# Expert stages: low-rank left products and right factors filled with zeros to 128 contracted rows instead of 33

## The chip, the cores and the metric

The kernel runs on one core of a Trainium2 chip. A core has TensorE (PE in the profile, with its weight loads as PEld), VectorE (DVE), ScalarE (ACT), GpSimd (POOL) and the queue of SyncE (SP), which issues DMAs. The metric is the time of one execution on the device, in microseconds. Before the change it is 5894.83 us, the median of three runs (5894.81, 5894.83 and 5903.06). The numbers of the trace come from one further, profiled execution.

## What is computed

An array x of 2 x 2048 rows of 256 values goes through four residual blocks, each on the layer-normed x: a causal attention of 16 heads with a linear position bias, an expert block, a hyperbolic attention of 16 heads, and the same expert block once more. The change touches the expert block alone. Cut to that, the reference is:

```python
x = hidden_states.reshape(-1, d_in)                  # 4096 rows of 256
scores = softmax(x @ gate_w.T)                       # 8 experts
weights, idx = top_k(scores, 2)
base = x @ W_lin.T + b_lin
t = einsum('nd,nkdr->nkr', x, left[idx])             # rank 4 for each expert
out_k = einsum('nkr,nkro->nko', t, right[idx])
lora = sum(weights[..., None] * out_k, axis=1)
return base + lora
```

The kernel takes all 8 experts at once: eight experts of rank 4 make 32 left products for each row, those of the six experts not chosen are multiplied by zero, and a 33rd column of ones brings in the bias `b_lin`.

## The kernel before

The four blocks are four stages, one after the other, with a barrier between them: `stage_attn_a`, `stage_ffn` as ffn0, `stage_attn_b`, `stage_ffn` as ffn1. Everything in a stage is ordered by hand: each engine has its own list, and semaphores tie the lists together. x stays in SBUF as `X`, 32 tiles of 128 rows.

An expert stage has two halves. In the first, for each of the 32 tiles, DVE normalizes (line 106), PE transposes the tile (line 302, two transposes) and multiplies it with the joint weight of 256 + 8 + 32 columns (line 311), DVE adds the 256 base columns to `X` (line 186), and ACT copies the 40 others to `raw` (line 270). Between these, DVE chooses the two best experts (`choose`, in five parts, for 16 tiles at a time) and writes the weighted left products to `tl` (line 232), 32 values for each row, beside which stands the column of ones that POOL wrote at the start of the stage (line 169).

In the second half PE takes the tiles in eight groups of four. `left(q)` transposes the four pieces of `tl` (line 322): the piece of 128 rows x 33 columns is the stationary operand and the identity is streamed, so 33 partitions x 512 come out in PSUM. ACT copies them to `tlT` (line 290). `right(q)` multiplies each of the four pieces, 33 contracted rows, with the right factors `ra` of 33 x 256 (line 332; a float32 product is two instructions, so eight for a group). DVE adds each pair of results to `X` (line 250, 16 in a stage), and in ffn0 takes the sums for the next norm behind it (line 77, two for each addition). In ffn1 SP sends each group of four tiles out (line 162). `ps_lora` has six banks, so PE can be at most six additions ahead of DVE. At the start of a stage DVE turns the sums into mean and deviation (lines 85 to 96, on all 32 tiles at once), with a square root on ACT (line 102) in the middle.

The weights of the expert block are loaded by `Experts.load`: for ffn0 behind the other loads of the first stage, for ffn1 at the start of that stage itself (lines 61 and 62). PE's list of an expert stage begins with a wait for these loads.

Of the kernel before, what the change touches and what calls it, by code (L numbers as in the profile page):

```python
# [10 lines left out]
F32 = mybir.dt.float32  # L11
# [7 lines left out]
P = 128  # L19
BATCH, SEQ, D = 2, 2048, 256  # L20
TB = SEQ // P
NT = BATCH * TB
KC = D // P
LN_EPS = 1e-5
BANK = 512


E, R = 8, 4
# [22 lines left out]
class Experts:  # L51


    def __init__(self, nc, env, ctx, name, w_cat, right_aug):
        self.nc, self.w_cat, self.right_aug = nc, w_cat, right_aug
        self.wc = ctx.enter_context(nc.sbuf_tensor(f"{name}_wc", [P, KC, NB_OUT], F32))
        self.ra = ctx.enter_context(nc.sbuf_tensor(f"{name}_ra", [E * R + 1, D], F32))
        self.loaded = env.ctx.enter_context(nc.semaphore(f"{name}_loaded"))

    def load(self, sp):  # L60
        sp.dma_start(self.wc[:, :, :], self.w_cat.rearrange("(c p) n -> p c n", p=P)).then_inc(self.loaded, 16)
        sp.dma_start(self.ra[:, :], self.right_aug).then_inc(self.loaded, 16)


class Norm:
# [44 lines left out]
def stage_ffn(nc, env, name, experts, norm, after=None, out=None):  # L110
# [3 lines left out]
    RA = ER + 1  # L114
# [3 lines left out]
    with ExitStack() as ctx:  # L118
        def sb(n, shape, dt=F32):
            return ctx.enter_context(nc.sbuf_tensor(f"{name}_{n}", shape, dt))  # L120

        def sem(n):
            return env.ctx.enter_context(nc.semaphore(f"{name}_{n}"))
# [5 lines left out]
        raw = sb("raw", [P, NT, E + ER])  # L129
        prob, rest, hit, first, second = (sb(n, [P, NT, E]) for n in ("prob", "rest", "hit", "first", "second"))  # L130
        row = sb("row", [P, 4, NT])
        tl = sb("tl", [P, NT, RA])
        tlT = sb("tlT", [RA, 2, 4 * P])
        rank_done, ones_done = sem("rank_done"), sem("ones_done")
        xn_done, xT_done, xT_copied = sem("xn_done"), sem("xT_done"), sem("xT_copied")
        joint_done, base_added, raw_copied = sem("joint_done"), sem("base_added"), sem("raw_copied")
# [9 lines left out]
            return env.psum[:, (2 + t % 4) * BANK + a:(2 + t % 4) * BANK + b]  # L146

        def ps_tlT(q):
            return env.psum[0:RA, q % 2 * BANK:(q % 2 + 1) * BANK]

        def ps_lora(n):

# [11 lines left out]

        @block.gpsimd
        def _(pool):
            for j in range(E):
                pool.memset(rank[:, j:j + 1], float(E - j)).then_inc(rank_done, 1)
            pool.memset(tl[:, :, ER:RA], 1.0).then_inc(ones_done, 1)

        @block.vector
        def _(dve):
# [119 lines left out]
        @block.tensor  # L292
        def _(pe):
            pe.wait_ge(experts.loaded, 32)

            def transpose_x(t):
                pe.wait_ge(xn_done, t + 1)

                if t >= 2:
                    pe.wait_ge(xT_copied, t - 1)  # L300
                for c in range(KC):
                    last = nc.tensor.transpose(ps_xT(t)[:, c * P:(c + 1) * P], xn[:, t % 4, c * P:(c + 1) * P], env.ident[:, :])  # L302
                last.then_inc(xT_done, 1)

            def joint(t):
                pe.wait_ge(xT_copied, t + 1)
                if t >= 4:
                    pe.wait_ge(base_added, t - 3)
                    pe.wait_ge(raw_copied, t - 3)
                for c in range(KC):  # L310
                    last = nc.tensor.matmul(ps_joint(t, 0, NB_OUT), xnT[:, t % 4, c * P:(c + 1) * P], wc[:, c, :],  # L311
                                            start=(c == 0), stop=(c == KC - 1))
                last.then_inc(joint_done, 1)

            def left(q):

                if q % (NQ // 2) == 0:
                    pe.wait_ge(tl_done, q // (NQ // 2) + 1)
                if q >= 2:
                    pe.wait_ge(tlT_copied, q - 1)  # L320
                for i in range(4):
                    last = nc.tensor.transpose(ps_tlT(q)[:, i * P:(i + 1) * P], tl[:, q * 4 + i, :], env.ident[:, :])  # L322
                last.then_inc(tlT_done, 1)

            def right(q):
                pe.wait_ge(tlT_copied, q + 1)
                for h in range(2):
                    n = 2 * q + h
                    if n >= NL:
                        pe.wait_ge(x_added, n - NL + 1)  # L330
                    for i in range(2):
                        last = nc.tensor.matmul(ps_lora(n)[:, i * D:(i + 1) * D],  # L332
                                                tlT[:, q % 2, (2 * h + i) * P:(2 * h + i + 1) * P], ra[:, :],
                                                start=True, stop=True, skip_group_check=True)
                    last.then_inc(lora_done, 1)

            for t in range(2):
                transpose_x(t)
            for t in range(NT):
                joint(t)  # L340
                if t + 2 < NT:
                    transpose_x(t + 2)

            pe.wait_ge(base_added, NT)
            pe.wait_ge(raw_copied, NT)
            pe.wait_ge(ones_done, 1)
            left(0)
            for q in range(NQ):
                if q + 1 < NQ and (q + 1) % (NQ // 2):
                    left(q + 1)  # L350
                right(q)
                if q + 1 < NQ and (q + 1) % (NQ // 2) == 0:
                    left(q + 1)
# [11 lines left out]
def stage_attn_a(nc, env, x, norm, after, experts, wqk, wv, wo, bo, slopes):  # L365
# [75 lines left out]
    with ExitStack() as ctx:  # L441
        def sb(n, shape, dt=F32):
            return ctx.enter_context(nc.sbuf_tensor(f"a_{n}", shape, dt))
# [144 lines left out]

        @block.gpsimd
        def _(pool):  # L590
            pool.memset(env.ident[:, :], 0.0).then_inc(ident_step, 1)
            pool.memset(env.ident_bf[:, :], 0.0).then_inc(ident_step, 1)
            pool.memset(env.ln_eps[:, :], LN_EPS).then_inc(ident_step, 1)
            pool.wait_ge(ident_step, 3)
            for m in (env.ident, env.ident_bf):
                pool.affine_select(out=m[:, :], in_=m[:, :], compare_op=ALU.not_equal, fill=1.0, base=0,
                                   pattern=[[-1, P]], channel_multiplier=1).then_inc(ident_step, 1)

            pool.iota(ahead[:, :], pattern=[[-1, SEQ]], base=SEQ - P, channel_multiplier=0,
                      allow_small_or_imprecise_dtypes=True).then_inc(ahead_done, 1)  # L600
            pool.wait_ge(ahead_done, 1)
            pool.affine_select(out=ahead[:, SEQ - P:SEQ], in_=ahead[:, SEQ - P:SEQ], compare_op=ALU.is_ge, fill=-BEYOND,
                               base=0, pattern=[[-1, P]], channel_multiplier=1).then_inc(ahead_done, 1)
            pool.wait_ge(bo_loaded, 16)
            for b in range(BATCH):
                for q in range(NX):

                    pool.wait_ge(xn_done, b * TB + 4 * q + 4)
                    xq = env.X[:, b * TB + 4 * q:b * TB + 4 * q + 4, :]
                    nc.gpsimd.tensor_tensor(xq, xq, bo_sb[:, :].unsqueeze(1).to_broadcast([P, 4, D]), ALU.add  # L610
                                            ).then_inc(bo_added, 1)
# [1228 lines left out]
```

## Time and profile before

| | |
|---|---|
| median of the runs | 5894.83 us (5894.81 to 5903.06) |
| the profiled execution | 5902.13 us |
| its span, first to last instruction | 5900.3 us |
| mean granted TensorE clock | 0.801 of 2.4 GHz |
| PE busy | 4364.9 us, 74% |
| DVE busy | 4660.2 us, 79% |
| ACT busy | 4513.9 us, 77% |
| POOL busy | 1432.0 us, 24% |

How to read it: busy times are sums over all stages, and say little on one of them. Times in the rows are microseconds from the start of the span. ffn0 lies at about 2288 to 2370 us and ffn1 at about 5818 to 5900 us, so the two expert stages are some 165 us of the 5900. A granted clock of 1.00 is 2.4 GHz and 0.50 is 1.2 GHz. Matmuls are pipelined and their ends are modelled, so the distance from start to start says more than a duration.

### The profile page before, as it was taken

The numbers are of one execution on the slowest core, as the hardware profiler recorded it, in microseconds if no ns is written. First come the engines' busy times: TensorE is split into PE (matmuls) and PEld (weight loads), VectorE is DVE, ScalarE is ACT, GpSimd is POOL, SyncE is SP. The second block draws the span as 40 slices with busy tenths as digits, with TensorE's granted clock in tenths as the row PEclk, the third lists the DMA queues.
The fourth block names the chain that finished last, engine by engine and source line by source line (L and its number), as shares of the span: only waits on it lengthen the run. The fifth ranks groups of instructions, "written<-read, shape, count | busy, mean of one in ns | idle before, by whom it ended". The sixth has DMA issues, their size and how long they took to land. (4 is left out here: it accounts for less than half of the span.)

```text
span 5900.3 us, 69208 instructions
## 1 busy us (share of the span) xinstructions
PE 4364.9 (74%) x22020; PEld 1837.5 (31%) x22020; DVE 4660.2 (79%) x7142; ACT 4513.9 (77%) x3668; POOL 1432.0 (24%) x1259
## 2 busy tenths in 40 slices
PE   8999999999999999546655665665565655655657
PEld 4555555555555556311111011111010111110105
DVE  7666666766666666589989899999998999998966
ACT  4555555555555554339999999999999999999993
POOL 0000000000000000234444444444444444444420
PEclk9999999999999998766666666666666667666667
DMA  1000000000000000169898989898989898989891
GB/s 39 5 5 5 5 7 7 5 5 6 5 5 5 5 2 1 34 171 192 182 193 182 193 182 193 182 193 182 193 182 194 182 193 182 194 182 194 180 197 62
DMA packets 149381, 637.99 MB, mean 108 GB/s; under 512 B 32662, under 2 KB 74840, under 8 KB 79064
## 3 DMA queue, kind: packets, MB, share of 16 engines
q0 software_dynamic: 73728, 536.90, 45.5%
q1 hardware_dynamic: 75224, 95.82, 4.8%
q8 instruction: 213, 3.49, 0.2%
q14 instruction: 216, 1.77, 0.1%
HBM read 69.46 MB, written 26.35 MB: 16 GB/s over the span
## 5 line engine op out<-in xcount | busy, mean ns | idle before, releaser
L1715 PE MATMUL psum<-b_qT,b_kT 126*128 126x512 bf16 x2048 | 921.8, 552 | 1116.0 <-DVE b_tiles L1445 1109.8
L1445 DVE SCALAR_TENSOR_TENSOR b_tiles<-b_ra_rep,b_cap,psum 128x1024 f32<-128x1024 f32 x1024 | 1263.0, 1274 | 281.9 <-DMA b_tiles<-b_tiles 182.1
L668 DVE CUSTOM_DVE_ANT_0 a_srow<-psum,a_bias 128x512 f32<-128x512 f32 (+3 forms) x1280 | 725.6, 607 | 494.2 <-PE psum L849 491.1
L727 ACT ACTIVATE a_pT<-psum 128x512 f32<-128x512 f32 (+3 forms) x1056 | 511.9, 527 | 657.2 <-PE psum L861 656.9
L1715 PEld LDWEIGHTS psum<-b_qT,b_kT 126*128 126x128 bf16 x2048 | 136.4, 108 | 2054.2 <-DVE b_tiles L1445 1882.7
L1452 DVE TENSOR_SCALAR b_tiles<-b_tiles 128x2048 f32<-128x2048 f32 x512 | 682.5, 1333 | 4.3
L861 PE MATMUL psum<-ident,a_srow 128*128 128x128 f32 x4352 | 625.6, 280 | 70.5 <-DVE a_pT L541 32.9
L1728 PE MATMUL psum<-b_tiles,b_v_aug 128*32 128x512 f32 x2736 | 592.0, 957 | 99.7 <-ACT b_tiles L1626 99.7
L1626 ACT ACTIVATE b_tiles<-b_tiles,b_sc 128x4096 f32<-128x4096 f32 x171 | 650.1, 3802 | 5.7
L1618 ACT ACTIVATE b_tiles<-b_tiles 128x4096 f32<-128x4096 f32 x171 | 613.3, 3610 | 35.4 <-DVE b_tiles L1088 34.5
L1295 POOL DMA_DIRECT2D b_tiles<-b_tiles x342 | 355.0, 1229 | 1172.9 <-ACT b_tiles L1618 1169.9
L745 ACT ACTIVATE a_srow<-a_srow,a_nmax 128x1536 f32<-128x1536 f32 (+15 forms) x512 | 610.4, 1197 | 23.1 <-DVE a_nmax L674 21.2
L849 PE MATMUL psum<-a_k,a_q 64*128 64x512 f32 (+3 forms) x2560 | 623.5, 572 | 0.0
L1624 ACT ACTIVATE b_tiles<-b_tiles 128x4096 f32<-128x4096 f32 x171 | 617.2, 3609 | 0.9
L1088 DVE TENSOR_TENSOR b_tiles<-b_tiles 128x2048 f32<-128x2048 f32 x258 | 590.3, 2288 | 0.0
L861 PEld LDWEIGHTS psum<-ident,a_srow 128*128 128x128 f32 x4352 | 475.0, 141 | 321.2 <-issue 151.9
L879 PE MATMUL psum<-a_pT,a_v 128*64 128x256 f32 (+1 forms) x4608 | 541.3, 374 | 14.7 <-ACT a_pT L727 10.8
L647 DVE TENSOR_SCALAR a_srow<-a_srow,a_zinv 128x1536 f32<-128x1536 f32 (+15 forms) x512 | 404.8, 791 | 18.2
L879 PEld LDWEIGHTS psum<-a_pT,a_v 128*64 128x64 f32 x4608 | 311.8, 136 | 284.6 <-issue 172.3
L1728 PE MATMUL psum<-X,b_v_aug 128*32 128x512 f32 x1360 | 288.6, 939 | 58.8 <-ACT X L1626 58.8
L1088 POOL TENSOR_TENSOR b_tiles<-b_tiles 128x2048 f32<-128x2048 f32 x84 | 319.7, 3806 | 44.2 <-DVE b_tiles L1452 44.0
L1626 ACT ACTIVATE X<-X,b_sc 128x4096 f32<-128x4096 f32 x85 | 323.2, 3802 | 2.8
(215 smaller groups left out, 5338.8 us busy)
## 6 DMA issues: line engine op xcount, KB each, us to landing
b_tiles<-b_tiles POOLq DMA_DIRECT2D x342, 1024.0 KB, 12.9
X<-b_tiles POOLq DMA_DIRECT2D x170, 1024.0 KB, 13.2
b_ra_rep<-ra_scratch SPq DMA_DIRECT2D x32, 1024.0 KB, 13.8
row_scratch<-b_tiles SPq DMA_DIRECT2D x6, 2048.0 KB, 13.9
b_qk_raw<-row_scratch SPq DMA_DIRECT2D x31, 288.0 KB, 8.8
X<-in_x_dram SPq DMA_DIRECT2D x8, 512.0 KB, 6.6
a_wqk<-in_wqk_dram SPq DMA_DIRECT2D x32, 128.0 KB, 2.6
x_scratch<-X SPq DMA_DIRECT2D x4, 1024.0 KB, 10.6
```

The costliest lines, as they stand in the source:

```text
L668: nc.vector.tensor_tensor_reduce(out=srow[:, n % ROWS, h, a:z], in0=bank(c % 2 * 2 + h, 0, z - a), in1=bias[:, h, off + a:off + z], scale= ...
L849: nc.tensor.matmul(bank(c % 2 * 2 + h, 0, z - a), q_sb[rows(h), tiles[n] * P:(tiles[n] + 1) * P], k_sb[rows(h), a:z], start=True, stop=Tru ...
L861: last = nc.tensor.transpose(bank(T_BANKS[e % 3], (jt - a) * P, (jt - a + 1) * P), srow[:, n % ROWS, h, jt * P:(jt + 1) * P], env.ident[:, :])
L879: last = nc.tensor.matmul(bank(6, lo, IB)[rows(h), :], v_sb[:, jt, rows(h)], pT[:, h, jt, lo:IB], start=(jt == 0), stop=(jt == 2 * ib + 1) ...
L1088: engine.tensor_tensor(y_slot(c), a, a, ALU.mult).then_inc(S["sq_" + name], 1)
L1445: nc.vector.scalar_tensor_tensor(out=a[:, s * HALF:(s + 1) * HALF], in0=ra_rep[:, j, s * HALF:(s + 1) * HALF], scalar=cap[:, j, k:k + 1], ...
L1452: nc.vector.tensor_scalar(a, a, 1.0, 1.0 + GUARD, ALU.add, ALU.max).then_inc(S["a_ready"], 1)
L1618: nc.scalar.activation(y, y, ACT.Sqrt, bias=-1.0).then_inc(S["root_done"], 1)
L1624: nc.scalar.activation(y, y, ACT.Ln).then_inc(S["ln_done"], 1)
L1626: nc.scalar.activation(y, y, ACT.Exp, bias=col(SHIFT), scale=col(NEG_S)).then_inc(S["w_done"], 1)
L1715: last = nc.tensor.matmul(half_ps(s)[:, i * BANK:(i + 1) * BANK], kT[:, j, k * P:(k + 1) * P], qT[:, j, cs], start=True, stop=True)
L1728: last = nc.tensor.matmul(bank(4 + j)[32 * i:32 * i + 32, :], v_aug[:, j, k, :], y_slot(c)[:, i * BANK:(i + 1) * BANK], start=(k == 0), st ...
```

## The change

`ra` gets 128 partitions instead of 33, and a new method `zero` lets POOL fill it with zeros before the DMA writes its first 33 partitions. SP waits for that before the two loads. `tl` gets 128 columns for each tile instead of 33, POOL fills columns 33 to 127 with zeros at the start of each expert stage, and `tlT` and its place in PSUM get 128 partitions. The transposes then load 128 x 128 instead of 128 x 33, ACT copies 128 x 512 instead of 33 x 512, and the products contract 128 rows instead of 33. What is computed is the same. PE waits for both fills before the first transpose of `tl`.

```diff
@@ class Experts
-        self.ra = ctx.enter_context(nc.sbuf_tensor(f"{name}_ra", [E * R + 1, D], F32))
+        self.ra = ctx.enter_context(nc.sbuf_tensor(f"{name}_ra", [P, D], F32))
+        self.zeroed = env.ctx.enter_context(nc.semaphore(f"{name}_zeroed"))
...
+    def zero(self):
+
+        self.nc.gpsimd.memset(self.ra[:, :], 0.0).then_inc(self.zeroed, 1)
+
     def load(self, sp):
+        sp.wait_ge(self.zeroed, 1)
         sp.dma_start(self.wc[:, :, :], self.w_cat.rearrange("(c p) n -> p c n", p=P)).then_inc(self.loaded, 16)
-        sp.dma_start(self.ra[:, :], self.right_aug).then_inc(self.loaded, 16)
+        sp.dma_start(self.ra[0:E * R + 1, :], self.right_aug).then_inc(self.loaded, 16)
@@ stage_ffn
-        tl = sb("tl", [P, NT, RA])
-        tlT = sb("tlT", [RA, 2, 4 * P])
+        tl = sb("tl", [P, NT, P])
+        tlT = sb("tlT", [P, 2, 4 * P])
...
-            return env.psum[0:RA, q % 2 * BANK:(q % 2 + 1) * BANK]
+            return env.psum[:, q % 2 * BANK:(q % 2 + 1) * BANK]
...
         def _(pool):
+            if out is not None:
+                experts.zero()
             for j in range(E):
                 pool.memset(rank[:, j:j + 1], float(E - j)).then_inc(rank_done, 1)
+
             pool.memset(tl[:, :, ER:RA], 1.0).then_inc(ones_done, 1)
+            pool.memset(tl[:, :, RA:P], 0.0).then_inc(ones_done, 1)
...
-            pe.wait_ge(ones_done, 1)
+            pe.wait_ge(ones_done, 2)
@@ stage_attn_a
         @block.gpsimd
         def _(pool):
+            experts.zero()
             pool.memset(env.ident[:, :], 0.0).then_inc(ident_step, 1)
```

On POOL, the start of ffn1 before (the eight small ones fill `rank`, the one of 128 x 32 the column of ones in `tl`):

```order
L168 MEMSET ffn_rank 128x1 x8
L169 MEMSET ffn_tl 128x32
```

and in the changed kernel:

```order
L63 MEMSET experts_ra 128x256
L176 MEMSET ffn_rank 128x1 x8
L178 MEMSET ffn_tl 128x32
L179 MEMSET ffn_tl 128x32x95
```

One fill of 256 elements for each partition now stands ahead of the others, and one of 32 x 95 = 3040 behind them. ffn0 has the last alone; the fill of its `ra` stands at the head of POOL's list of the whole program, ahead of the identity.

On SP, the loads at the start of ffn1 before:

```order
L61 DMA experts_wc<-in_w_cat_dram 128x2x296
L62 DMA experts_ra<-in_right_aug_dram 33x256
```

and in the changed kernel:

```order
L67 DMA experts_wc<-in_w_cat_dram 128x2x296 [waits experts1_zeroed]
L68 DMA experts_ra<-in_right_aug_dram 33x256
```

The load of the joint weight, which PE needs first, is queued behind the fill of `ra` too. On PE nothing moves: the list keeps its length and order, and only the sizes of the transposes change.

## Rows read from the trace of the kernel before

**Rows 1.** The chain of waits, end of ffn1: start, duration, what, with instruction count.
```profile
5889.14 7.14 PE psum L332 x16
...
5896.30 0.69 DVE X L250
```
**Rows 2.** Busy time by stretch: stretch, its length, engines' busy us, clock, DMA, GB/s.
```profile
2292.00:2294.00 2.00, 2.00 (x5) 1.27 (x5) 0.00 (x0) 0.07 (x1) 0.00 (x0) 0.50 0.00 0
...
2296.00:2330.00 34.00, 33.66 (x166) 25.48 (x166) 24.65 (x73) 16.57 (x57) 0.00 (x0) 1.00 0.00 1
2340.00:2368.00 28.00, 28.00 (x73) 19.35 (x72) 21.00 (x45) 2.96 (x5) 0.00 (x0) 0.50 0.00 1
...
5870.00:5896.00 26.00, 26.00 (x68) 17.94 (x66) 10.45 (x16) 2.96 (x5) 0.00 (x0) 0.50 0.41 141
```
**Rows 3.** Timeline of PE, second half of ffn1: start, duration, instruction, idle before.
```profile
5863.61 1.06 PE L322 MATMUL psum<-ident,ffn_tl 128*33 128x128 f32 x8 [0.81 <-DVE X L186]
5864.95 1.99 PE L332 MATMUL psum<-experts_ra,ffn_tlT 33*128 33x256 f32 x8 [0.28 <-ACT ffn_tlT L290]
...
5867.43 2.35 PE L332 MATMUL psum<-experts_ra,ffn_tlT 33*128 33x256 f32 x8
...
5877.82 1.92 PE L322 MATMUL psum<-ident,ffn_tl 128*33 128x128 f32 x8
5879.67 3.78 PE L332 MATMUL psum<-experts_ra,ffn_tlT 33*128 33x256 f32 x8
```
**Rows 4.** Timeline of DVE, second half of ffn0.
```profile
2340.40 0.68 DVE L250 TENSOR_TENSOR X<-psum,X 128x512 f32<-128x512 f32 x1
...
2348.68 0.67 DVE L250 TENSOR_TENSOR X<-psum,X 128x512 f32<-128x512 f32 x1
...
2369.42 0.75 DVE L77 BATCH_NORM_STATS2 ln_stats<-X 128x6 f32<-128x256 f32 x2
```
**Rows 5.** The eight DMAs of line 162, which send the result out.
```profile
DMA to landing us min/median/max: 2.9/2.9/3.3
```
**Rows 6.** Timeline of PE at the start of the hyperbolic attention: 128-column weights.
```profile
2373.24 1.94 PE L1683 MATMUL psum<-ident,b_tiles 128*128 128x128 f32 x8 [4.59 <-DVE b_tiles L106]
```
**Rows 7.** Lines 290 and 1587, copies out of PSUM: duration in ns, min/median/max.
```profile
L290 ACT ACTIVATE ffn_tlT<-psum x16: 575/591/591, 2334.2 to 5889.2; 33x512 f32<-33x512 f32 x16
...
L1587 ACT ACTIVATE b_tiles<-psum x16: 591/594/598, 2375.2 to 2513.6; 128x512 f32<-128x512 f32 x16
```
**Rows 8.** Timeline of POOL and DVE, start of the hyperbolic attention.
```profile
2370.46 0.95 POOL L1265 MEMSET b_v_aug<- 128x1024 f32 x1 [82.07 <-POOLq L118]
...
2371.00 0.45 DVE L89 TENSOR_SCALAR ln_mean<-ln_tmp 128x32 f32<-128x32 f32 x1
```
**Rows 9.** Timeline of POOL and DVE at the start of the program.
```profile
0.74 0.20 POOL L591 MEMSET ident<- 128x128 f32 x1 [0.29 <-POOLq L1830]
...
4.24 2.48 DVE L618 TENSOR_SCALAR a_bias<-a_ahead,a_slope 128x2048 f32<-128x2048 f32 x2 [4.24 <-POOL a_ahead L602]
```
**Rows 10.** Timeline of POOL, DVE and PE at the start of ffn0.
```profile
2288.23 0.16 POOL L169 MEMSET ffn_tl<- 128x32 f32 x1
...
2288.50 0.18 DVE L89 TENSOR_SCALAR ln_mean<-ln_tmp 128x32 f32<-128x32 f32 x1
...
2290.56 1.09 PE L302 MATMUL psum<-ident,ffn_xn 128*128 128x128 f32 x4 [4.39 <-DVE ffn_xn L106]
```
**Rows 11.** The same at the start of ffn1.
```profile
5817.99 0.16 POOL L169 MEMSET ffn_tl<- 128x32 f32 x1
...
5818.58 0.18 DVE L92 TENSOR_SCALAR ln_tmp<-ln_tmp 128x32 f32<-128x32 f32 x1
...
5819.76 1.38 DVE L106 TENSOR_SCALAR ffn_xn<-X,ln_mean,ln_rstd 128x256 f32<-128x256 f32 x4
...
5821.26 1.11 PE L302 MATMUL psum<-ident,ffn_xn 128*128 128x128 f32 x4 [4.75 <-DMA experts_ra<-in_right_aug_dram]
```
**Rows 12.** Line 610, POOL's slowest elementwise instruction here: duration in ns.
```profile
L610 POOL TENSOR_TENSOR X<-X,a_bo x8: 2357/2375/2453, 15.3 to 1148.6; 128x1024 f32<-128x1024 f32 x8
```

## The prediction

> **What bounds the kernel now.** I read the chain of waits at the end first. It is PE alone: from the start of ffn1's second half to its end, transposes (line 322) and products (line 332) follow each other, and only the last addition on DVE and the DMA behind it come after [rows 1]. The other expert stage and the barriers make each of them a chain of its own: what a stage saves at its end, the kernel saves.
>
> The busy times by stretch tell what kind of time this is [rows 2]. In the first half of ffn0, with 128 contracted rows throughout, the granted clock is 1.00 (2.4 GHz) over 34 us. In the second half of either expert stage it is 0.50 (1.2 GHz), for 28 us in ffn0 and 26 us in ffn1, although PE is busy for every microsecond of them (28.00 of 28.00, 26.00 of 26.00). The clock was at 0.50 at the start of ffn0 too, at 2292 to 2294, with PE busy for 2.00 of 2.00; there the instructions contract 128 rows, and from 2296 on it is 1.00. So equal busy shares lead to a clock that comes back in one place and stays low in the other, and what differs is the size: 33 contracted rows in the products, 33 stationary columns in the transposes. The change makes both 128.
>
> The timeline of PE gives the price of the low clock. In ffn1 the first groups ran before the clock fell: group 0's products start at 5864.95 and group 1's at 5867.43, a period of 2.48 us [rows 3]. The last 16 product instructions take 7.14 us at the low clock [rows 1], of which some 0.3 is the end of the last one, so 0.43 each; at twice the clock that is 0.21, and 1.71 for the eight of a group. The timeline of DVE in ffn0 shows its own pace: six additions with their 12 sums from 2340.40 to 2348.68, 1.38 us each, with no wait [rows 4]. That is less than 1.71 us of products for one addition at 1.2 GHz and more than 0.85 at 2.4 GHz.
>
> **ffn0, second half.** Now it begins its additions at 2340.40 and ends with the last sums at 2369.42 + 0.75 = 2370.17 [rows 4]. With the clock at 1.00, PE needs 2.48 for two additions and DVE 2.76, so DVE is late, and PE fills its six banks ahead of it: 2340.40 + 16 x 1.38 = 2362.5. Gain 7.7 us. PE is then occupied for 2.48/2.76, some 90%, still in 128-row work.
>
> **ffn1, second half.** DVE has no sums here, so PE bounds. At the full clock groups 0 to 2 start their products at 5864.95, 5867.43 and 5869.91, group 3 follows without transposes between at 5871.62 and ends at 5873.33. Then two groups are transposed and one is copied: 5864.95 - 5863.61 = 1.34 at this clock, and 0.2 for the step into it, so group 4 starts at 5874.9, 5 at 5877.4, 6 at 5879.8, 7 at 5881.6 and the last product is out at 5883.5. Now DVE's last addition starts at 5896.30 [rows 1]. Gain 12.8 us. What is late next is the last DMA: one takes 2.9 us to land [rows 5], and the last two would be issued 1.7 us apart. Their overlap may give back some tenths.
>
> **The larger tiles themselves** I cost at nothing. Eight transposes with 33-column weights take 1.92 us at 0.50 [rows 3], eight with 128-column weights 1.94 [rows 6]. The ACT copy of 33 x 512 takes 591 ns, one of 128 x 512 594 [rows 7]. The products stream 256 columns either way. Sixteen transposes' loads lie beside streaming; were each group 0.03 us longer, it would be 0.2 us for a stage.
>
> **The fills.** POOL fills 128 x 1024 in 0.95 us [rows 8] and 128 x 128 in 0.20 [rows 9], 0.84 ns for an element, so 3040 elements take 0.20 + 2912 x 0.84 ns = 2.64 us. PE needs it 45 us later; POOL has nothing else there. But DVE does not escape it. At 2371.00 DVE's small tensor_scalar of line 89 took 0.45 us where it takes 0.18 in ffn0 [rows 8, 10], and it ended at 2371.45, 0.04 us after POOL's fill (2370.46 + 0.95 = 2371.41). It was held to the end of that fill.
>
> In ffn0 the fill would start about 0.1 behind the column of ones, at 2288.33, and end at 2290.97. DVE's line 89, which starts at 2288.50 now [rows 10], would end at 2291.0 instead of 2288.68: 2.3 us. Behind it are queued the rest of the moments, the root on ACT and the normalizing, and PE's first transpose (2290.56) waits for these. Cost 2.3 us, all on the path.
>
> In ffn1 the fill starts 0.3 us later, behind that of `ra`, and catches line 92 (5818.58) in place of line 89: it ends at about 5821.1 instead of 5818.76, 2.3 us later. So normalizing starts at 5822.1 instead of 5819.76 [rows 11], and PE 0.56 us behind it as in ffn0, at 5822.7. Now PE starts at 5821.26, since it waits for the DMA of `ra`. Cost 1.4 us. The new wait of SP, for a fill of 256 elements (0.31 us), moves the two loads, and all eight outgoing DMAs are queued behind them; the loads would land at 5821.6, covered by the later DVE. Without that cover they would cost 0.3.
>
> At the start of the program 0.3 us of fill stands ahead of the identity, and DVE's first instruction waits for POOL's list at 4.24 [rows 9]; DVE then runs without a gap up to the first normalized tile. Cost 0.3.
>
> The Trainium skill (SBUF — State Buffer, Who interferes with whom) says that VectorE and GpSimd arbitrate for a shared port pair as an exclusive lock, and that the one which issues second blocks until the first has finished. The row above agrees with it over the 0.41 us for which line 89 and the fill overlap; that a fill three times as long holds three times as long follows by the rule, and without any hold the sum would be 3.7 us lower.
>
> **The sum.** -7.7 - 12.8 + 2.3 + 1.4 + 0.3 = -16.5 us. The profiled execution took 5902.13 us (span 5900.3 and 1.8 around it) and would take 5885.6. It lies 7.3 above the median of the runs, 5894.83, at the upper of two levels that these runs show (5894.8 twice, 5903.06 once). From the median the same sum gives 5878.3.
>
> **Bounds.** No row shows a strided fill of this size. From below, it holds DVE for nothing: -20.2 in all (the SP wait then costs 0.3). From above, it runs like POOL's slowest elementwise instruction, 2375 ns for 1024 elements [rows 12]: 7.05 us, which costs 6.7 in ffn0 and 5.8 in ffn1. I take the memset row, being the same instruction. The clock's gain is 0 at worst. Above, it is what I counted, as PE in ffn1 and DVE in ffn0 have nothing left to give.
>
> **Rivals.**
> *The clock does not come back* (14%). It may fall at the pause before the second half and depend on values, the rows that are added being zeros. For it: no row shows matmuls on mostly zero weights by themselves. Against it: the identity that each transpose streams is nearly all zeros, and transposes stand in the stretches at 1.00. Then only costs are left, 4.0 us: 5898.8.
>
> The Trainium skill (TensorE: Matmul & The Clock Gate, Part 1: The HAM clock gate) ties the granted clock to how busy TensorE has recently been. By that rule a TensorE busy for 28 us on end would have been at full clock already, and the fill of rows could change nothing; the 0.50 of both second halves speaks against it here. By the rule the time would be that of this rival.
>
> *The fill holds nobody* (8%): memset and line 89 could have met by chance. Against it stand the 0.04 us between their ends. -20.2: 5874.6.
>
> *The hold is long and the gain is gone: slower* (4%). One mechanism, POOL's fill in front of the moments of both stages. At the slow rate of 2.3 ns for an element it costs 6.7 + 5.8 + 0.3 = 12.8 us, and with the clock still at 0.50 the time is 5907.6. With no gain any hold makes it slower, and it passes 0.2% from about 2.2 ns for an element. Against it: both memset rows give 0.84.
>
> *The same long hold with the clock back* (4%): -20.5 + 12.8 = -7.7, 5887.1.
>
> *The clock dips once* (6%), at the pause where it falls now, and returns as at 2292 to 2296: some 4 us at half speed, 2 us in ffn1, nothing in ffn0 where PE has its lead: -14.5, 5880.3.
>
> **Chances.** The forecast has 64% and its own range is 5872 to 5888: the sum, half a microsecond for each of its terms, and the 8 us between two levels of the runs, as the new median may fall on either. The range of 5868 to 5900 takes in the case without a hold and the one in which the clock stays. A measurement of this kernel can tell about 0.2%, 11.8 us, from no change. Faster by more: the forecast, the dip and the case without a hold, 78%, of which some 13 points are lost to the upper level: 0.65. Within 0.2%: 0.31. Slower by more: 0.04.
>
> **What would show it.** Right: a clock of 1.00 in both second halves; in ffn0 16 additions 1.38 us apart with no wait for PE; in ffn1 group periods near 2.48 us; a fill of about 2.6 us on POOL beside a line 89 or 92 that takes over 2 us. Wrong: 0.50 in the second halves with 128 rows, additions in ffn0 still waiting for PE, or line 89 at 0.18 beside the fill. Since the stages between them are untouched, the hyperbolic attention should keep its length within the few microseconds by which runs differ.

## The result, and the profile after

The changed kernel takes 5887.29 us (median of 15 runs, 5883.70 to 5892.09), the kernel before 5900.65 us in the 15 runs that now stand beside it (5894.36 to 5906.00). The ratio is 0.9979 with an interval of 0.9971 to 0.9987: faster by about 12 us, from 8 to 17. The forecast was -16.5 us. Added to the median of 5894.83 that was known then, it gave 5878.3, 9 us below what was measured; 5.8 of these 9 are the median of before, which moved up with more runs, and from the new one the forecast would have given 5884.2.

The profiled execution after the change has a span of 5885.5 us, 14.8 less than the 5900.3 of before. Busy times hardly move: PE 4348.3 us after 4364.9, DVE 4662.9 after 4660.2, POOL 1434.0 after 1432.0. What moves is in the two expert stages. The busy times by stretch (stretch, its length, busy us of PE, weight loads, DVE, ACT and POOL, granted clock, DMA share, GB/s), of the changed kernel:

```profile
2294.00:2296.00 2.00, 1.96 (x4) 1.41 (x5) 0.00 (x0) 0.38 (x1) 0.00 (x0) 0.50 0.00 0
2298.00:2300.00 2.00, 2.00 (x10) 1.38 (x9) 0.74 (x2) 0.59 (x2) 0.00 (x0) 0.85 0.00 0
2340.00:2356.00 16.00, 15.02 (x74) 11.38 (x72) 15.38 (x38) 3.48 (x6) 0.00 (x0) 1.00 0.01 2
5866.00:5880.00 14.00, 13.73 (x75) 11.70 (x74) 11.73 (x24) 3.48 (x6) 0.00 (x0) 1.00 0.60 202
```

Both second halves now run at 1.00 for as long as PE has work in them, where they ran at 0.50 [rows 2]; in ffn0 the clock falls at 2360.03, when PE's last product has been out since 2357.54. The first two rows show a loss that comes with it: the clock returns in the stretch 2298 to 2300, while before it was already at 1.00 from 2296 on.

The timeline of PE in the second half of ffn1 of the changed kernel, with DVE's last addition (start, duration, instruction, idle before it), answers to [rows 3] and [rows 1]:

```profile
5863.94 1.99 PE L342 MATMUL psum<-experts_ra,ffn_tlT 128*128 128x256 f32 x8 [0.25 <-ACT ffn_tlT L300]
5865.77 0.60 PE L332 MATMUL psum<-ident,ffn_tl 128*128 128x128 f32 x4
5866.20 1.89 PE L342 MATMUL psum<-experts_ra,ffn_tlT 128*128 128x256 f32 x8
...
5873.37 1.99 PE L342 MATMUL psum<-experts_ra,ffn_tlT 128*128 128x256 f32 x8 [0.25 <-ACT ffn_tlT L300]
...
5877.81 3.62 PE L342 MATMUL psum<-experts_ra,ffn_tlT 128*128 128x256 f32 x16
...
5881.46 0.69 DVE L260 TENSOR_TENSOR X<-psum,X 128x512 f32<-128x512 f32 x1 [0.17 <-PE psum L342]
```

Group 1's products start 2.26 us after group 0's, not the 2.48 that the first groups of before showed, and the last addition starts at 5881.46. The timeline of DVE in ffn0, which answers to [rows 4]:

```profile
2343.28 0.68 DVE L260 TENSOR_TENSOR X<-psum,X 128x512 f32<-128x512 f32 x1
...
2363.95 0.67 DVE L260 TENSOR_TENSOR X<-psum,X 128x512 f32<-128x512 f32 x1
```

Fifteen periods in 20.67 us are 1.38 us each, with no wait for PE. And the start of ffn0, POOL, DVE and PE, which answers to [rows 10]:

```profile
2288.43 2.63 POOL L179 MEMSET ffn_tl<- 128x3040 f32 x1
2288.65 2.45 DVE L95 TENSOR_SCALAR ln_mean<-ln_tmp 128x32 f32<-128x32 f32 x1
...
2292.90 1.09 PE L312 MATMUL psum<-ident,ffn_xn 128*128 128x128 f32 x4 [6.59 <-DVE ffn_xn L112]
```

The fill takes 2.63 us, and the small DVE instruction beside it, 0.18 us long before, takes 2.45 and ends 0.04 us after it.

Each stage counted from the start of its first DVE instruction, and ffn1 to the end of the span, the two profiles compare so (us, worked out from the timelines). "Addition" is an instruction of line 250, now 260, "product" one of line 332, now 342:

| | before | after | difference | forecast |
|---|---|---|---|---|
| first attention, to ffn0 | 2288.00 | 2288.15 | +0.15 | +0.3 |
| ffn0: start of normalizing | 2.00 | 4.19 | +2.19 | +2.3 |
| ffn0: from there to the first addition | 50.40 | 50.94 | +0.54 | 0 |
| ffn0: first to last addition | 28.29 | 20.67 | -7.62 | -7.7 |
| hyperbolic attention | 3447.27 | 3448.54 | +1.27 | 0 |
| ffn1: PE's first transpose | 3.50 | 5.00 | +1.50 | +1.4 |
| ffn1: from there to the first product | 43.68 | 44.65 | +0.97 | 0 |
| ffn1: first product to last addition | 31.35 | 17.53 | -13.82 | -12.8 |

The rows of the first and of the hyperbolic attention say little: over all profiles of the experiments below, ffn0 begins between 2286.09 and 2291.97 us, with no order by kernel, and the hyperbolic attention varies by 3.6 us. The effects of the change are read from the two expert stages.

### The profile page after: what moved, and what is told of

It is laid out like the page before. It is cut to its first block and busy times, and to the rows that moved or that the text cites. A ratio compares the mean times of both kernels' runs of the same rounds, so it can differ in the third digit from the quotient of the medians.

```text
span 5885.5 us, 69212 instructions
## 1 busy us (share of the span) xinstructions
PE 4348.3 (74%) x22020; PEld 1827.2 (31%) x22020; DVE 4662.9 (79%) x7142; ACT 4513.0 (77%) x3668; POOL 1434.0 (24%) x1263
```

## The experiments

Eleven more kernels ran. Most differ from each other by less than their runs scatter (some 4 to 6 us up and down), so beside the median against that of the kernel before, measured together with it, and the ratio with its 95% interval, I give what the profiles show by stage, which in the second halves repeats within a few hundredths of a microsecond as long as the clock stays at 1.00. The columns ffn0 and ffn1 are the lengths of the stages. There is one profile of each kernel. All numbers in us:

| kernel | median, before | ratio (interval) | ffn0 | ffn1 | hyperbolic attention |
|---|---|---|---|---|---|
| before | | | 82.49 | 82.56 | 3447.27 |
| changed | 5887.29, 5900.65 | 0.9979 (0.9971 to 0.9987) | 77.59 | 71.21 | 3448.54 |
| fills only | 5907.16, 5902.51 | 1.0008 (0.9998 to 1.0018) | 78.63 | 87.17 | 3447.69 |
| rows only | 5882.48, 5902.51 | 0.9967 (0.9954 to 0.9979) | 75.09 | 70.49 | 3447.83 |
| columns only | 5907.56, 5902.51 | 1.0007 (0.9998 to 1.0017) | 78.84 | 87.42 | 3448.02 |
| filled to 64 | 5885.28, 5902.51 | 0.9972 (0.9960 to 0.9983) | 75.02 | 71.58 | 3447.78 |
| ones | 5887.67, 5903.99 | 0.9974 (0.9965 to 0.9984) | 77.86 | 71.22 | 3448.79 |
| fill in pieces | 5886.80, 5903.99 | 0.9972 (0.9961 to 0.9983) | 78.71 | 71.75 | 3448.56 |
| late fill | 5882.59, 5903.99 | 0.9967 (0.9955 to 0.9979) | 75.60 | 69.37 | 3447.74 |
| rows only, late, loads reordered | 5882.81, 5903.99 | 0.9966 (0.9954 to 0.9978) | 75.15 | 68.76 | 3448.28 |
| pieces with gaps | 5885.95, 5902.80 | 0.9971 (0.9960 to 0.9982) | 75.47 | 69.38 | 3450.84 |
| with 11 and 14 transposes more | 5879.86, 5902.80 | 0.9960 (0.9947 to 0.9974) | 75.53 | 66.92 | 3450.60 |
| with 20 and 26 transposes more | 5880.83, 5903.52 | 0.9963 (0.9950 to 0.9977) | 72.93 | 67.12 | 3449.84 |

The theory: the second halves ran at half clock because their matmuls used 33 of 128 rows; the fills cost what they hold DVE. The rivals: the clock came back for another reason (the larger transposes, the moved stage), zeros are worth less than values, and the hold is a coincidence.

**Fills only.** The changed kernel with the sizes of before at the matmuls:

```diff
-                    last = nc.tensor.transpose(ps_tlT(q)[:, i * P:(i + 1) * P], tl[:, q * 4 + i, :], env.ident[:, :])
+                    last = nc.tensor.transpose(ps_tlT(q)[:, i * P:(i + 1) * P], tl[:, q * 4 + i, 0:RA], env.ident[:, :])
...
-                                                tlT[:, q % 2, (2 * h + i) * P:(2 * h + i + 1) * P], ra[:, :],
+                                                tlT[0:RA, q % 2, (2 * h + i) * P:(2 * h + i + 1) * P], ra[0:RA, :],
```

> The changed kernel with both fills and the larger tiles kept, but transposes of 33 columns and products of 33 rows as before. If the size of the matmuls carries the gain: a granted clock of 0.50 in both second halves, their lengths as before (29.8 us in ffn0 from the first addition of line 250 to the last sums, 31.4 us in ffn1 from the first product to the last addition), and the fills' cost alone, about 2.7 us in ffn0 and 2.5 us in ffn1: some 5 us slower than before. If instead the fills, by moving the stage against the clock's state, brought the clock back: 1.00 in the second halves and a time as of the changed kernel, some 13 us faster than before.

ACT copies 33 partitions again too. Measured: 4.65 us slower than before by the medians, with an interval that reaches from no change to 0.18%. In ffn1 the second half takes 33.54 us, more than the 31.35 of before, since the clock fell one group earlier. Busy times of its second halves, ffn0 and ffn1:

```profile
2352.00:2364.00 12.00, 12.00 (x31) 8.40 (x31) 11.27 (x25) 1.18 (x2) 0.00 (x0) 0.50 0.00 0
5868.00:5890.00 22.00, 22.00 (x58) 14.86 (x58) 9.27 (x17) 2.58 (x5) 0.00 (x0) 0.50 0.35 120
```

In ffn0 the expectation missed: first to last addition took 21.65, not 28.3. This time the clock stayed at 1.00 through the first groups, PE got ahead of DVE by its six banks, and most of what the low clock cost was hidden behind DVE. So what ffn0 loses to the low clock depends on when it falls, from 1 us here to 7.6 in the profile of before. The fall was late in the next kernel with both fills and 33-row products as well (columns only, 21.60), so it may belong to where the fills put the stage. Whether the gain in ffn0 differs from one execution to the next is not shown, as there is one profile of before.

**Rows only and columns only.** In the first, `tl` is 33 wide again, POOL fills `tlT` (1024 elements for each partition, once a stage) and ACT writes its first 33 partitions:

```diff
-            pool.memset(tl[:, :, RA:P], 0.0).then_inc(ones_done, 1)
+            pool.memset(tlT[:, :, :], 0.0).then_inc(ones_done, 1)
...
-                nc.scalar.activation(tlT[:, q % 2, :], ps_tlT(q), ACT.Copy).then_inc(tlT_copied, 1)
+                nc.scalar.activation(tlT[0:RA, q % 2, :], ps_tlT(q), ACT.Copy).then_inc(tlT_copied, 1)
```

> Products contract 128 rows (tlT filled with zeros once per stage, 1024 elements for each partition), transposes load 33 columns as before. If the products carry the clock: 1.00 in both second halves, additions in ffn0 1.38 us apart, ffn1's second half about 17.5 us. If the 33-column transposes also count, some of ffn1 runs at 0.50 and its second half is 20 us or longer. The fill takes 0.95 us in place of 2.63 and holds the moments for about 0.7 us in place of 2.3: about 3 us faster than the changed kernel in all. For the step between transposes and products (2.48 us per group before, 2.2 after the change): if unequal contracted rows make it, 2.2 here, since both contract 128; if the 33 columns of the stationary operand make it, 2.5.

In the second, the transposes stay as in the changed kernel, and the products contract 33 rows:

```diff
-                                                tlT[:, q % 2, (2 * h + i) * P:(2 * h + i + 1) * P], ra[:, :],
+                                                tlT[0:RA, q % 2, (2 * h + i) * P:(2 * h + i + 1) * P], ra[0:RA, :],
```

> Transposes load 128 columns as in the changed kernel, ACT copies 33 of the 128 partitions, products contract 33 rows as before. If the products carry the clock: 0.50 in both second halves, the gain is gone, some 5 us slower than before. If the transposes carried it: 1.00 and the changed kernel's time. The group period while the clock is still 1.00: 2.5 if unequal contracted rows make the step, 2.2 if the stationary columns do.

Busy times of the second half of ffn1, rows only:

```profile
5862.00:5876.00 14.00, 13.73 (x75) 11.52 (x73) 11.74 (x24) 3.44 (x6) 0.00 (x0) 1.00 0.58 195
```

and columns only:

```profile
5868.00:5890.00 22.00, 22.00 (x59) 15.38 (x58) 8.21 (x13) 2.95 (x5) 0.00 (x0) 0.50 0.35 120
```

The two have the same products in number and in streamed columns, and PE is the busier in the second. The clock is at 1.00 with 128 contracted rows and at 0.50 with 33. In ffn1 the rows of the products carry the whole gain; the 128-column transposes alone bring none of it (33.79 us against 31.35 in the second half), and with 33-column transposes it is whole (17.52 against 17.53). In ffn0 the same kernels show 21.60 us and 20.68 from first to last addition, so against kernels with the fills the rows are worth 0.9 to 1.0 us there. The 7.6 us against the profile of before hold besides them the earlier fall of the clock, and the profiles do not separate the two. Rows only also costs less at the start, since its fill takes 0.95 us in place of 2.63.

**Filled to 64.** `tl`, `tlT`, its PSUM and the product take 64 instead of 128:

```diff
-        tl = sb("tl", [P, NT, P])
-        tlT = sb("tlT", [P, 2, 4 * P])
+        tl = sb("tl", [P, NT, 64])
+        tlT = sb("tlT", [64, 2, 4 * P])
```

> Everything filled to 64 instead of 128: products contract 64 rows, transposes load 64 columns. If any low count of rows loses the clock and only a full array keeps it, 0.50 in the second halves and a time near before. If half the rows are enough: 1.00 there (the scores of the first attention contract 64 rows in a stretch at 1.00, though among others of 128), with a fill of 992 elements, about 0.9 us, and a hold of about 0.7: 2 to 3 us faster than the changed kernel. I hold the second likelier. Group period 2.5 if unequal contracted rows make the step.

Busy times of the second half of ffn1:

```profile
5862.00:5877.00 15.00, 14.76 (x75) 10.92 (x74) 11.82 (x26) 3.44 (x6) 0.00 (x0) 1.00 0.52 175
```

64 contracted rows keep the clock at 1.00 here. Its second half of ffn1 takes 18.63 us, 1.1 more than with 128, and the timeline of PE says why. Weight loads (PEld) and matmuls around group 1's transposes, filled to 64:

```profile
5861.12 1.99 PE L342 MATMUL psum<-experts_ra,ffn_tlT 64*128 64x256 f32 x8 [0.27 <-ACT ffn_tlT L300]
5863.04 0.36 PEld L332 LDWEIGHTS psum<-ident,ffn_tl 128*64 128x64 f32 x4 [0.33 <-issue]
5863.04 0.63 PE L332 MATMUL psum<-ident,ffn_tl 128*64 128x128 f32 x4
5863.60 1.99 PE L342 MATMUL psum<-experts_ra,ffn_tlT 64*128 64x256 f32 x8
```

and with rows only, where transposes and products both contract 128 rows:

```profile
5860.23 1.99 PE L342 MATMUL psum<-experts_ra,ffn_tlT 128*128 128x256 f32 x8 [0.28 <-ACT ffn_tlT L300]
5861.85 0.55 PEld L332 LDWEIGHTS psum<-ident,ffn_tl 128*33 128x33 f32 x4
5862.06 0.60 PE L332 MATMUL psum<-ident,ffn_tl 128*33 128x128 f32 x4
5862.50 1.89 PE L342 MATMUL psum<-experts_ra,ffn_tlT 128*128 128x256 f32 x8
```

With 64 and 128 rows in turn, the transposes' weight load starts with the transposes, 1.92 us behind the products' start, and the period of a group is 2.48. With 128 and 128 it starts 0.21 ahead of them, while the products still run, and the period is 2.27. Columns only, with 33 and 128 rows and 128-column weights, has 2.50 and 2.51 at the full clock (first three groups of its ffn0). So the step comes with unequal contracted rows, not with the stationary columns. The Trainium skill (TensorE: Matmul & The Clock Gate, Step-by-step: what each phase is for) describes how TensorE pulls a weight load ahead of matmuls in flight; these rows agree where the sizes match, and show no load pulled ahead where they differ.

**Ones.** Columns 33 to 127 of `tl` filled with ones; the rows of `ra` that meet them are zero, so the sums are the same:

```diff
-            pool.memset(tl[:, :, RA:P], 0.0).then_inc(ones_done, 1)
+            pool.memset(tl[:, :, RA:P], 1.0).then_inc(ones_done, 1)
```

> The changed kernel with columns 33 to 127 of tl filled with ones instead of zeros (the rows of ra that they meet stay zero, so the sums are the same). If the clock counts rows and columns in use and not their values: everything as in the changed kernel, 1.00 in both second halves, same time within its spread. If zeros are worth less: a difference in where the clock falls or returns, most of all in the stretch of ffn0 in which PE waits for DVE.

From the first product to the last addition the second halves take 26.19 and 17.52 us, with zeros 26.19 and 17.53. The values in the stationary operand made no difference. In both runs they meet rows of zeros in `ra`, so values other than zero in both were not tried. The clock was at 1.00 even where both were zeros.

**The fill in pieces, late, and with gaps.** Three ways of placing it:

```diff
-            pool.memset(tl[:, :, RA:P], 0.0).then_inc(ones_done, 1)
+            for t in range(NT):
+                pool.memset(tl[:, t, RA:P], 0.0).then_inc(ones_done, 1)
```

> The changed kernel with its fill of 3040 elements for each partition cut in 32 fills of 95 (about 0.17 us each). If a tensor_scalar of DVE is held only until the POOL instruction under way has ended: each of the small DVE instructions is held for at most 0.2 us, normalizing starts about 0.3 us later than before the change in place of 2.2 and 2.5 us, and the kernel is some 3 us faster than the changed one. If POOL keeps DVE out for as long as it has fills queued: the hold stays at 2.3 us or, with 32 fixed costs, grows to 4 us and more.

This one missed. The start of ffn0, POOL and DVE, fill in pieces:

```profile
2289.65 3.71 POOL L180 MEMSET ffn_tl<- 128x95 f32 x32
2289.86 3.53 DVE L95 TENSOR_SCALAR ln_mean<-ln_tmp 128x32 f32<-128x32 f32 x1
```

A piece lasts 0.12 us, and yet DVE's instruction was held 3.5 us, to the end of the last piece. Cutting made the hold longer, since 32 pieces take more than one fill. So either DVE is kept out as long as POOL has the next fill standing ready, or until POOL stops filling at all. The run with gaps tells these apart; each piece waits for the one before:

```diff
+                pool.wait_ge(ones_done, 1 + t)
                 pool.memset(tl[:, t, RA:P], 0.0).then_inc(ones_done, 1)
```

> The fill in 32 pieces again, now each piece waits for the one before to have ended, so POOL's queue never has a second fill standing ready behind the one under way. If DVE was kept out because the next piece was already behind the first (the run in pieces held line 95 for 3.5 us): here it gets in at the first gap, is held for about 0.2 us, and normalizing starts some 0.3 us later than before the change. If a DVE tensor_scalar is kept out until POOL stops filling altogether: held for the whole row of fills again, over 4 us with the gaps.

Start of ffn0, POOL (the first piece alone) and DVE, pieces with gaps:

```profile
2286.90 0.18 POOL L181 MEMSET ffn_tl<- 128x95 f32 x1
2286.96 0.18 DVE L95 TENSOR_SCALAR ln_mean<-ln_tmp 128x32 f32<-128x32 f32 x1
```

The fills now stretch over 7.78 us, and DVE's line 95 takes 0.18 us as if they weren't there; normalizing starts 2.00 us into the stage, as before the change. So DVE is kept out by fills that follow each other without a gap. The third way puts the whole fill where DVE has time:

```diff
+            pool.wait_ge(xn_done, 12)
             pool.memset(tl[:, :, RA:P], 0.0).then_inc(ones_done, 1)
```

> The changed kernel with POOL's fill of tl behind the twelfth normalized tile, in the first half of the stage. If the hold is real but DVE has slack there (it is ahead of PE by up to four tiles of 1.22 us): normalizing starts as early as before the change in ffn0, one normalization of line 112 takes some 2.5 us, and PE waits 0 to 1 us for it. Some 3 to 4 us faster than the changed kernel. If the fill had cost nothing at the head of the stage: same time as the changed kernel.

Late fill, ffn0:

```profile
2302.92 2.63 POOL L180 MEMSET ffn_tl<- 128x3040 f32 x1 [16.13 <-DVE ffn_xn L112]
2303.68 2.02 DVE L112 TENSOR_SCALAR ffn_xn<-X,ln_mean,ln_rstd 128x256 f32<-128x256 f32 x1
2305.75 0.44 PE L313 MATMUL psum<-ident,ffn_xn 128*128 128x128 f32 x2 [0.31 <-DVE ffn_xn L112]
```

A normalization of 0.40 us takes 2.02, and PE waits 0.31 us for it; at the head of the stage the fill cost 2.19. The stages are 2.0 and 1.8 us shorter than the changed kernel's; the medians point the same way, 5882.59 against the 5887.67 of the run with ones, which was measured together with it and whose second halves are those of the changed kernel.

**The best version, and the clock at the start of a stage.** The first, "rows only, late, loads reordered" in the table, puts together what the runs had shown. Beside the edits of rows only:

```diff
     def load(self, sp):
-        sp.wait_ge(self.zeroed, 1)
         sp.dma_start(self.wc[:, :, :], self.w_cat.rearrange("(c p) n -> p c n", p=P)).then_inc(self.loaded, 16)
+        sp.wait_ge(self.zeroed, 1)
...
-            pool.memset(tl[:, :, RA:P], 0.0).then_inc(ones_done, 1)
+            pool.wait_ge(xn_done, 12)
+            pool.memset(tlT[:, :, :], 0.0).then_inc(ones_done, 1)
```

> What the runs so far point to, in one kernel: only the products are filled to 128 rows (tlT filled once per stage, 1024 elements, behind the twelfth normalized tile), the transposes stay at 33 columns, SP loads the joint weight ahead of its wait for the fill of ra, and ffn0's ra is filled behind the position table instead of ahead of the identity. Gains as measured, 7.6 us in ffn0 and 13.8 us in ffn1, costs of the fills near 0 (at most 0.5 us for each stage, and up to 1.5 us where the clock returns later in the first half): 20 to 22 us faster than before, 6 to 8 us faster than the changed kernel. If the costs of the changed kernel were not those of the fills: no faster than the run with rows only.

21.2 us faster than before by the medians, and the stages 7.3 and 13.8 us shorter than before. Against the run with ones, which stands for the changed kernel here, it is 4.9 us faster, not 6 to 8, and the medians do not tell it from the late fill (5882.59); by the stages it is 1.1 us better than that. What remained open was the +0.54 and +0.97 between PE's start and the second half. Over the profiles, the time from PE's first transpose to the first one of `tl` follows the moment at which the clock returns (after that first transpose): 3.3 us and 42.34 (ffn1 of before), 4.6 and 42.98 (ffn0 of before), 5.3 and 43.31 (ffn1 of the changed kernel), 5.7 and 43.52 (ffn0 of it), 6.5 and 43.93 (ffn1, rows only). That is 40.7 plus half of the time at the low clock. The two stages of the late fill, which holds DVE for longer in that stretch, lie 0.5 us above this line (5.0 and 43.73, 3.1 and 42.81). To test it, PE was given work while DVE computes the moments: transposes of the identity into a bank that nobody reads, which are no part of the computation.

```diff
+            for i in range(14 if out is not None else 11):
+                nc.tensor.transpose(env.psum[:, 7 * BANK:7 * BANK + P], env.ident[:, :], env.ident[:, :])
             pe.wait_ge(experts.loaded, 32)
```

> The best version so far with 11 (ffn0) and 14 (ffn1) more transposes of the identity on PE at the start of each expert stage, into a bank that nobody reads, while DVE computes the moments. In the ten second-half profiles so far the first half of a stage takes 40.7 us plus half of the time for which the clock stays at 0.50 after PE's first transpose (3.1 to 6.5 us). If that time is what it costs, keeping PE occupied brings the clock back sooner: some 1 to 3 us at 0.50 in place of 3.4 to 5.2, first halves near 41.5 us, 1 to 3 us faster in all than the best version. If the return of the clock has nothing to do with it: first halves of 42.4 to 43.9 us as so far.

Start of ffn1 with 14 of them, the timeline of PE:

```profile
5812.22 1.72 PE L306 MATMUL psum<-ident 128*128 128x128 f32 x14 [1.25 <-PEq L991]
5815.20 0.66 PE L315 MATMUL psum<-ident,ffn_xn 128*128 128x128 f32 x4 [1.26 <-DMA experts_ra<-in_right_aug_dram]
```

and the busy times of the stretch in which the true transposes begin:

```profile
5815.00:5818.00 3.00, 2.54 (x13) 1.90 (x14) 0.91 (x3) 1.34 (x5) 0.00 (x0) 1.00 0.00 0
```

In ffn1 the clock never fell, and the first half took 41.06 us. That is 0.35 us more than the 40.7 of the line above, and why is open. In ffn0 the clock fell all the same, 0.3 us after the eleventh had ended, in the pause of 1.18 us before the first true transpose, and that half took 43.63: no gain. The pause alone does not decide it, since the one of 1.26 us in ffn1 of this run lost nothing. The last run closed the pause of ffn0 with 20 of them, and has 26 in ffn1:

> As the run with 11 and 14 more transposes, with 20 (ffn0) and 26 (ffn1). In that run those of ffn1 held the clock at 1.00 through the start of the stage, those of ffn0 took 1.39 us, ended 1.18 us before DVE's first tile, and the clock fell in that pause. If the pause is what lost it: with 20 of them, and the clock still at 1.00 as they begin, ffn0's first half takes about 41.1 us like ffn1's; if the clock is already at 0.50 as they begin, 20 take 4.3 us and hold PE's first transpose up by 1.7 us, for a clock that returns up to 4 us sooner after it: no gain or a small loss in ffn0. ffn1 as in that run. In all 0 to 2.5 us faster than it, or up to 1 us slower.

The start of ffn0 with 20 of them, the timeline of PE:

```profile
2289.02 2.37 PE L306 MATMUL psum<-ident 128*128 128x128 f32 x20 [1.84 <-PEq L454]
2291.59 0.67 PE L315 MATMUL psum<-ident,ffn_xn 128*128 128x128 f32 x4 [0.20 <-DVE ffn_xn L112]
```

and the busy times just behind:

```profile
2292.00:2294.00 2.00, 1.79 (x9) 1.25 (x9) 0.41 (x2) 0.87 (x4) 0.00 (x0) 1.00 0.00 0
```

Now ffn0 too begins at 1.00 and its first half takes 41.03 us. Three other profiles began ffn0 at 1.00 as well, those of the fill in pieces, of the pieces with gaps and of the 11 extra transposes, and in them the clock fell 1.35, 1.51 and 1.66 us into the stage. Here it did not fall. Where the clock is at 0.50 already as the stage begins, as in the profile of before, no run shows what extra transposes do. The stages are 9.6 and 15.4 us shorter than before the change. By the medians both runs with extra transposes are 22.9 and 22.7 us faster than before, a ratio of 0.9960 (0.9947 to 0.9974) for the first; the version without was 21.2 faster and the changed kernel 13.4. The intervals of the ratios overlap a little even between the changed kernel and these, as the runs of before scatter; what separates them is the stages of the profiles, and that none of the ten runs with extra transposes (5876.29 to 5882.45) was as slow as the fastest of the 15 of the changed kernel (5883.70), though these were measured at other times. Between the versions with and without extra transposes the medians decide nothing; that gain, 2.2 and 1.6 us by the stages, rests on the profiles.

## Why the prediction came out right, step by step

The sign, the mechanism and the range held: 5887.29 lies in 5868 to 5900, and 12 to 15 us of 16.5 came. In the two expert stages the terms add up to -16.8 us and the profiles show -16.2. That this is so close is in part luck: ffn1's second half was counted 1.0 us too small, and the time at the low clock at the start of both stages, 1.5 us together, was missing with the opposite sign. The time alone would not have told the forecast from the rival of a long hold with the clock back, which gave 5887.1; the trace does, by the fill of 2.63 us.

*ffn0's second half, -7.7:* -7.62 in the profile pair. The run with fills only shows what the step left out: how much the low clock costs here depends on how far PE was ahead when it fell (28.29 us in the profile of before, 21.65 with fills and 33 rows). The forecast took the moment of that fall as given. A profile of before with a later fall would have given a smaller gain. That this is why the medians moved 13.4 and not 16.5 is argued, not shown.

*ffn1's second half, -12.8:* -13.82. The step that failed is the group period, which I took from the first groups of before, 2.48 us, as the price at the full clock. It holds a step between 33- and 128-row work that the change removes as well. With equal rows it is 2.17 to 2.27, and four such periods (groups 0 to 2 and 4 to 6), 0.2 to 0.3 us each, are the microsecond that was missing. From group 2 to group 4 the timeline has 5.00 us, and the forecast had 4.99.

*The larger tiles at nothing:* right for PE, whose 128-column weights cost no streaming time, and for ACT (597 ns after 591). The sum speaks of sixteen transposes of `tl`; there are 32 in a stage, and nothing in it hangs on that.

*The fills, +2.3 and +1.4:* +2.19 and +1.50. The fill was forecast at 2.64 us and took 2.63; the line 89 of before, now 95, was held to its end in both stages. In ffn1 it was line 95 again and not line 98: it started at 5814.78, 0.03 us ahead of the long fill but 0.02 behind the fill of ones (5814.76, 0.15 us), and was held through both; the delay is the same. The wait of SP was covered as forecast: PE waited for DVE there, not for the DMA. The rule of the Trainium skill (SBUF — State Buffer, Who interferes with whom) says that the second to issue blocks until the first has finished; the trace agrees for the one long fill in ffn0. In the run in pieces, and in ffn1 with the fill of ones ahead of the long one, the two differ, and the measurement decides: DVE waited for all the fills that followed without a gap, 32 of them in the first case, and not only for the one that was under way.

*The start of the program, +0.3:* DVE's first instruction started at 4.49 instead of 4.24, +0.25. That ffn0 began 0.15 later shows nothing, as its start varies by 6 us between the profiles.

*The bounds:* the sum without a hold, -20.2, leaves out one of its two costs of 0.3, the start of the program or the wait of SP; with both it is -19.9. The forecast does not rest on it.

*Missing, the step that put the first halves at nothing:* +0.54 and +0.97, the time for which PE ran at the low clock at the start of a stage. I took the first halves as fixed and gave no reason. With PE's start moved against the clock's return, it ran at 1.2 GHz for 5.7 and 5.3 us in place of 4.6 and 3.3, and half of that is lost.

*The rivals:* that the clock would not come back fell with the rows of the changed kernel, and that zeros count for less fell with it too, and with the run of ones. The single dip did not come: in ffn1 the clock is at 1.00 from 5824.55 to the end, in ffn0 it falls only after PE's last product. The rule that ties the clock to how busy TensorE is (the Trainium skill, TensorE: Matmul & The Clock Gate, Part 1: The HAM clock gate) gives another result than these runs: in two kernels with PE busy throughout, it was at 1.00 with 128 rows and at 0.50 with 33. That the fill holds nobody fell in the profile after. The long hold did not occur, since a strided fill runs at the rate of a plain one, 0.84 ns for an element. What stays open is why the hyperbolic attention differs between the profiles (3447.27 to 3450.84 us, with no order by kernel), by more than most effects here.

## What to carry to other kernels

Read the granted clock by stretch next to PE's busy share: a stretch that stays at half clock for 26 us with PE fully busy, as here, is a reason to look at the contracted rows of its matmuls (a few microseconds of it stand at the start of a stage with 128 rows too). Filling the rows with zeros can pay for itself: with 33 rows, 13.8 us in ffn1's second half, and in ffn0, where VectorE hides most of it once PE is ahead, from 1.0 to 7.6 us by when the clock falls. Fill as little as is needed (the buffer that is read again and again, once, rather than the one that is written each time), and put the fill where VectorE has slack, or cut it in pieces with gaps between them: at the head of a stage it held VectorE, and with it every engine that waits for the first normalized tile. When a step is priced from a trace at another state, check what else differs in that state, such as the change of rows between neighbouring matmuls.

## What the runs showed of the hardware that I had not expected

Half the rows were as good as all for the clock here: 64 contracted rows kept it at 1.00, with 33 it was at 0.50. Between matmuls of unequal contracted rows the next weight load was not pulled ahead, which cost about 0.2 to 0.3 us for each group of transposes and products (2.48 against 2.17 to 2.27). And 32 fills of 0.12 us without gaps held a tensor_scalar of VectorE for 3.53 us, while the same fills each waiting for the last, over 7.78 us, held it not at all.
